# Reordering the first chunk of a three-layer interaction kernel

## The edit

All of it concerns chunk 0. The squares of the rest of stages 0, 1 and 2 move from VectorE to ScalarE, with a semaphore of their own. ScalarE copies the first operands of stage 1's pairs into PSUM in slot 6, and VectorE reads them there. The low splits of o0 move: stage 1's from slot 10 to slot 9 on VectorE, where within a slot the split stands ahead of the slot's multiply-adds; stage 0's high split now stands ahead of the third part of w1 on ScalarE. One low part of w1 (8) moves from GpSimd to VectorE's slot 4. VectorE's low parts of w0 move from slot 33 to 30, with w0r first. Two of four filling matmuls ahead of group 0 go.

```diff
--- before.py
+++ after.py
@@ -60,8 +60,7 @@
 ACT_FORMS = ({34: (1, 0), 39: (1, 1)}, {11: (0, 2), 24: (1, 0), 36: (1, 1)})
 PE_G = 1
 PE_LAYER2 = {15 + n: range(5 * n, min(5 * n + 5, F)) for n in range(8)}
-DVE_FIRST = {5: tuple((1, t) for t in range(NZ)), 10: ((2, 0), (2, 1)), 11: ((2, 2),), 13: ((2, 3), (2, 4)),
-             14: ((2, 5), (2, 6))}
+DVE_FIRST = {5: tuple((1, t) for t in range(NT)), 10: ((2, 0), (2, 1)), 11: ((2, 2),), 13: ((2, 3), (2, 4)), 14: ((2, 5),)}
 PE_FIRST = {9: tuple((1, t) for t in range(NZ)), 12: ((2, 0), (2, 1)), 13: ((2, 2),), 14: ((2, 3),), 15: ((2, 4),),
             16: ((2, 5), (2, 6))}
 DVE_FIRST.update({24 + t: ((3, t),) for t in range(NT)})
@@ -70,13 +69,15 @@
 FINE = (0, 1, 2, 3, 4, 5)
 ACT_FINE = ({38: 0, 39: 1}, {7: 2, 9: 3, 18: 4, 22: 5, 30: 0, 37: 1})
 DVE_FINE = ({39: 0}, {2: 1, 10: 2, 13: 3, 21: 4, 25: 5, 33: 0})
-SPLIT_FIRST = {10: 1, 18: 2}
-ACT_W0, DVE_W0 = 22, 33
+ACT_SPLIT, DVE_SPLIT = {10: 1, 18: 2}, {9: 1, 18: 2}
+ACT_SQUARES = {7: 1, 13: 2}
+ACT_FORM0 = 6
+ACT_W0, DVE_W0 = 22, 30
 ACT_O0 = 3 * NQ + 3
 DVE_O0 = 3 * NQ + 5
 ACT_Y2 = 23
 ACT_WEIGHTS = {0: (3,), 1: (4, 5, 6), 2: (7,), 3: (8, 9)}
-DVE_WEIGHTS = {2: 6, 5: 9}
+DVE_WEIGHTS = {2: 6, 4: 8, 5: 9}
 ACT_SUM = 5
 ACT_COPY = 3
 ACT_X = (22, 25)
@@ -87,7 +88,7 @@
 
 def made(st, t):
 
-    return min(st, LEAD + 1) * NZ + max(st - LEAD - 1, 0) * NT + t + 1
+    return st * NT + t + 1
 
 
 def fine(st, t):
@@ -246,6 +247,7 @@
         w0_ready, w1h_ready, b2_ready = sem("w0_ready"), sem("w1h_ready"), sem("b2_ready")
         w1l_ready = [sem(f"w1l_ready{q}") for q in range(NW)]
         z_ready, z_used = sem("z_ready"), sem("z_used")
+        zs_ready, xf_ready = sem("zs_ready"), sem("xf_ready")
         o0h_ready, o0l_ready = sem("o0h_ready"), sem("o0l_ready")
         p_ready, mac_done, t_ready, pool_done = sem("p_ready"), sem("mac_done"), sem("t_ready"), sem("pool_done")
         t0_ready = sem("t0_ready")
@@ -352,7 +354,7 @@
             pool.memset(xe[:, :, 0, :, F:FX].bitcast(f32), 1.0).then_inc(xd_set, 1)
             pool.memset(xe[:, :, 1, :, F:FX].bitcast(f32), 0.0).then_inc(xd_set, 1)
             pool.memset(xd[:, :, :, :, :, :].bitcast(f32), 0.0).then_inc(xd_set, 1)
-            for q in (1, 3, 5, 7, 8):
+            for q in (1, 3, 5, 7):
                 low_weights(pool, q)
 
             def low_rest(c, sums):
@@ -445,8 +447,7 @@
 
                 c = st - LEAD
                 act.wait_ge(xa_in[k], 16 * c)
-                if c > 2 or k:
-                    act.wait_ge(z_ready, made(st, 2 * k - 1) if k else made(st - 1, NT - 1))
+                act.wait_ge(z_ready, made(st, 2 * k - 1) if k else made(st - 1, NT - 1))
                 act.activation(xa_p[:, :], xa[:, k, :], ACT.Copy).then_inc(xa_ready, 1)
 
             def high_pairs(st, t):
@@ -512,18 +513,33 @@
                 n = BATCHES[k] * GB
                 act.activation(y2[:, 0:n], y2_p[:, 0:n], ACT.Identity, bias=b2x[:, 0:1]).then_inc(y2_ready, 1)
 
-            for q in range(3):
+            def square_rest(st):
+
+                c, a, e = STAGES[st]
+                at = slice(a // S, e // S)
+                act.wait_ge(rest_in[st], 16)
+                act.activation(zb0[:, at, :], xb0[:, at, :], ACT.Square).then_inc(zs_ready, 1)
+
+            square_rest(0)
+            for q in range(2):
                 high_weights(q)
             act.wait_ge(bias_in, 32)
             split_o0(0)
+            high_weights(2)
             for c in range(NCH):
                 act.wait_ge(xn_in[c % 2], (c // 2 + 1) * 16)
                 for slot in range(SLOTS):
                     b, q = c * BPC + slot // NQ, slot % NQ
                     if slot == ACT_Y2 and c * BPC in ENDS:
                         finish_y2(ENDS.index(c * BPC))
-                    if c == 0 and slot in SPLIT_FIRST:
-                        split_o0(SPLIT_FIRST[slot])
+                    if c == 0 and slot == ACT_FORM0:
+                        act.wait_ge(first_in[1], 32)
+                        act.activation(xa_p[:, 0:FORMS * S].rearrange("p (k s) -> p k s", s=S), xa[:, :, S:2 * S], ACT.Copy)\
+                           .then_inc(xf_ready, 1)
+                    if c == 0 and slot in ACT_SPLIT:
+                        split_o0(ACT_SPLIT[slot])
+                    if c == 0 and slot in ACT_SQUARES:
+                        square_rest(ACT_SQUARES[slot])
                     if c == 0 and slot in ACT_WEIGHTS:
                         for k in ACT_WEIGHTS[slot]:
                             high_weights(k)
@@ -575,11 +591,8 @@
                     dve.wait_ge(ahead_in, 32)
                 if c == 0 and t == (0 if st else 2):
                     dve.wait_ge(first_in[st], 32)
-                if t == NT:
-                    dve.wait_ge(rest_in[st], 16)
-                    at = slice(a // S, e // S)
-                    dve.tensor_tensor(zb0[:, at, :], xb0[:, at, :], xb0[:, at, :], ALU.mult).then_inc(z_ready, 1)
-                    return
+                if st == 1 and t == 0:
+                    dve.wait_ge(xf_ready, 1)
                 if c:
                     dve.wait_ge(xs_in[t], 16 * c)
                 if c == 1 and t % 2 == 0:
@@ -593,6 +606,8 @@
                     else:
                         dve.wait_ge(z_used, used(*user))
                 of = xa[:, t // 2, a:e] if c < 2 else xa_p[:, :]
+                if st == 1:
+                    of = xa_p[:, t // 2 * S:t // 2 * S + S]
                 dve.tensor_tensor(z[:, v % ZR, 0:e - a], of, xs[:, t, a:e], ALU.mult)\
                    .then_inc(z_ready, 1)
 
@@ -643,7 +658,7 @@
             pair_weights(2, 4)
             make_pairs(0, 2)
             pair_weights(4, NZ)
-            for t in range(3, NZ):
+            for t in range(3, NT):
                 make_pairs(0, t)
             low_weights(dve, 0)
             dve.wait_ge(bias_in, 32)
@@ -658,17 +673,17 @@
                     if c == 0:
                         if slot == DVE_W0:
                             dve.wait_ge(w0h_ready, 1 + len(FINE))
+                            dve.tensor_tensor(w0r[RH:RH + REST, :], w0s[RH:RH + REST, NT, :],
+                                              w0r[RH:RH + REST, :].bitcast(f32), ALU.subtract).then_inc(w0r_ready, 1)
                             for k, t in enumerate(FINE):
                                 dve.tensor_tensor(w0fl[:, k, :], w0s[:, t, :], w0fh[:, k, :].bitcast(f32), ALU.subtract)\
                                    .then_inc(w0f_ready, 1)
-                            dve.tensor_tensor(w0r[RH:RH + REST, :], w0s[RH:RH + REST, NT, :],
-                                              w0r[RH:RH + REST, :].bitcast(f32), ALU.subtract).then_inc(w0r_ready, 1)
                         if slot in DVE_WEIGHTS:
                             low_weights(dve, DVE_WEIGHTS[slot])
                         for st, t in DVE_FIRST.get(slot, ()):
                             make_pairs(st, t)
-                        if slot in SPLIT_FIRST:
-                            split_low(SPLIT_FIRST[slot])
+                        if slot in DVE_SPLIT:
+                            split_low(DVE_SPLIT[slot])
                     elif slot in DVE_PAIRS and c + 1 < NCH:
                         make_pairs(LEAD + c + 1, DVE_PAIRS[slot])
                     if slot in DVE_AHEAD[c > 0] and c + 2 < NCH:
@@ -725,7 +740,10 @@
                     pe.matmul(o0_p[:, a:e], w0fl[:, k, :], zfh[:, n, a:e], start=False, stop=False)
                     pe.matmul(o0_p[:, a:e], w0fh[:, k, :], zfl[:, n, a:e], start=False, stop=False).then_inc(z_used, 1)
                     return
-                pe.wait_ge(z_ready, made(st, t))
+                if t == NT:
+                    pe.wait_ge(zs_ready, st + 1)
+                else:
+                    pe.wait_ge(z_ready, made(st, t))
                 if t == 0 and st:
                     pe.wait_ge(o0l_ready, st)
                 at, rows = (w0s[:, t, :], z[:, v % ZR, 0:e - a]) if t < NT else (w0s[0:REST, t, :], zb0[:, a // S:e // S, :])
@@ -811,7 +829,7 @@
                 layer0(0, t)
                 if t == 1:
                     keep_clock(*idle, 6)
-            keep_clock(*idle, 4)
+            keep_clock(*idle, 2)
             for c in range(NCH):
                 for slot in range(SLOTS):
                     b, q = c * BPC + slot // NQ, slot % NQ
```

## The program it belongs to

```python
def _cin_forward(x, weights, biases):
    x0 = x; xk = x                      # x: (1024, 39, 16) float32
    fields = [39, 128, 128, 128]; outs = []
    for idx, s in enumerate([128, 128, 128]):
        fk = fields[idx]
        w = weights[idx].reshape(39, fk, s)
        out = jnp.einsum('bid,bjd,ijs->bsd', x0, xk, w) + biases[idx][None, :, None]
        outs.append(out)
        xk = out
    return jnp.sum(jnp.concatenate(outs[1:], axis=1), axis=-1)
```

## Baseline

| what | us |
|---|---|
| median of three runs | 1173.55 (1173.46 to 1173.84) |
| the profiled execution, its own time | 1173.43 |
| its span in the profile | 1171.6 |
| TensorE matmuls busy | 1154.7 (99%) |
| VectorE busy | 1057.3 (90%) |
| ScalarE busy | 891.8 (76%) |
| GpSimd busy | 931.3 (79%) |
| chain that ended last | TensorE 97%, VectorE 1%, DMA 1%, issue 1% |

### One profiled run, no edit

How to read it: one execution, slowest core, us unless ns; L and a number is a source line. 1 busy time by engine, 2 the same in 40 slices (tenths; PEclk the granted TensorE clock), 3 DMA queues, 4 the chain that set the end, 5 groups by cost and what they waited for, 6 DMA issues and landing times.

```text
span 1171.6 us, 21250 instructions
## 1 busy us (share of the span) xinstructions
PE 1154.7 (99%) x5191; PEld 945.9 (81%) x5191; DVE 1057.3 (90%) x3263; ACT 891.8 (76%) x2847; POOL 931.3 (79%) x967
## 2 busy tenths in 40 slices
PE   6999999999999999999999999999999999999998
PEld 4778888888888788888888888788888888888787
DVE  6799999999999299999999999399999999999476
ACT  4588888888888288888888888288888888888374
POOL 5578888888888288888888888288888888888375
PEclk9899999999999999999999999999999999999999
DMA  7432323233322223222333231223222332221000
GB/s 214 157 107 69 95 85 137 91 95 90 95 68 54 74 68 101 68 66 91 94 91 95 70 94 42 87 68 84 59 89 93 92 94 75 90 82 55 7 12 3
DMA packets 95392, 96.71 MB, mean 83 GB/s; under 512 B 42944, under 2 KB 56816, under 8 KB 95140
## 3 DMA queue, kind: packets, MB, share of 16 engines
q1 hardware_dynamic: 94116, 94.30, 26.8%
q10 hardware_dynamic: 1152, 1.06, 0.3%
HBM read 89.03 MB, written 1.05 MB: 77 GB/s over the span
## 4 chain that ended last, share of the span: by engine, by line
PE 97%; DVE 1%; DMA 1%; issue 1%; SPq 0%; ACT 0%; DVEq 0%
PE p L767 25%; PE p L768 25%; PE p L769 25%; PE p L799 5%; PE o_p L724 4%; PE o_p L725 4%; PE o_p L726 4%; PE p L786 2%; PE p L782 2%; PE p L783 2%; PE o_p L733 1%; DMA gs<-w 1%; PE o_p L715 1%; PE p L837 0%; DVE acc L631 0%
## 5 line engine op out<-in xcount | busy, mean ns | idle before, releaser
L631 DVE SCALAR_TENSOR_TENSOR acc<-p,xn,acc 128x128 f32<-128x128 f32 x2564 | 714.5, 342 | 75.7 <-PE p L769 67.5
L478 ACT ACTIVATE tm<-p,xn 128x128 f32<-128x128 f32 x2044 | 587.3, 380 | 178.3 <-PE p L769 173.2
L767 PE MATMUL p<-w1h,o0h 128*128 128x512 f32 (+1 forms) x1280 | 507.4, 396 | 4.8 <-issue 4.4
L768 PE MATMUL p<-w1l,o0h 128*128 128x512 f32 (+1 forms) x1280 | 498.8, 390 | 0.0
L769 PE MATMUL p<-w1h,o0l 128*128 128x512 f32 (+1 forms) x1280 | 498.8, 390 | 0.0
L398 POOL TENSOR_TENSOR su<-su,tm 128x512 f32<-128x512 f32 x255 | 346.7, 1360 | 122.1 <-ACT tm L478 49.6
L767 PEld LDWEIGHTS p<-w1h,o0h 128*128 128x128 f32 x1280 | 241.0, 188 | 56.3 <-issue 6.6
L769 PEld LDWEIGHTS p<-w1h,o0l 128*128 128x128 f32 x1280 | 240.9, 188 | 52.3
L768 PEld LDWEIGHTS p<-w1l,o0h 128*128 128x128 f32 x1280 | 241.0, 188 | 48.4 <-issue 1.2
L386 POOL TENSOR_TENSOR su<-tm 128x512 f32<-128x512 f32 x128 | 166.9, 1304 | 41.2 <-ACT tm L478 41.0
L613 DVE TENSOR_TENSOR zfl<-z,zfh 128x512 fp32r<-128x512 f32 x180 | 169.2, 940 | 0.0
(11 more groups left out here) (61 smaller groups left out, 877.5 us busy)
## 6 DMA issues: line engine op xcount, KB each, us to landing
xs<-xp SPq DMA_DIRECT2D x187, 256.0 KB, 3.9
xa<-xq SPq DMA_DIRECT2D x93, 256.0 KB, 2.9
xd<-xe SPq DMA_DIRECT2D x256, 20.0 KB, 1.9
xb<-xr SPq DMA_DIRECT2D x31, 152.0 KB
w2s<-w SPq DMA_DIRECT2D x1, 2496.0 KB, 10.3
xn<-xt SPq DMA_DIRECT2D x31, 78.0 KB, 2.1
gs<-w SPq DMA_DIRECT2D x9, 256.0 KB, 6.0
xs<-xp SPq DMA_DIRECT2D x1, 768.0 KB, 6.2
```

The lines of the kernel that those rows point to most:

```text
L478: mul = act.activation(tm[:, k, S * j:S * j + S], p_p[BANK["p", g]][:, S * j:S * j + S], ACT.Copy, scale=xn[:, b // BPC % 2, b % BPC, i:i ...
L631: dve.scalar_tensor_tensor(out=dst, in0=src, scalar=xn[:, b // BPC % 2, b % BPC, i:i + 1], in1=dst if n >= 2 else t0[:, :] if n else b1row ...
L767: pe.matmul(dst, high, wh, start=True, stop=False)
L768: pe.matmul(dst, high, wl, start=False, stop=False)
```

## Timing with the edit

New time over old: 0.9946, so faster.

The changed kernel takes 1167.24 us (median of six runs, 1166.21 to 1168.05) against 1173.55 us (median of six, 1172.79 to 1174.20). The ratio is 0.9946, with a 95% interval of 0.9933 to 0.9959: 6.3 us faster. The six executions do not all run alike: in three, TensorE's mean granted clock over the span was 0.999 and they took 1167.57 to 1168.05 us; in the other three it was 1.000 and they took 1166.21 to 1166.92 us. The profiled execution is the slowest of the first three (1168.05 us, span 1166.3 us).

A forecast was written before the change was run, and what follows sets the result against it. TensorE was taken to bound the kernel, at 97% of the chain that ended last. Group 10's earlier start (4.3 us), the clock (2.6) and w0r (1.3) sum to 8.2 us, less half a us: 1165.8 us, range 1163.8 to 1169.0.

The forecast's parts named there:

- The pairs: VectorE ahead of group 10: with first operands in PSUM, six pairs take about 2 us instead of 3.75, 1.7 saved.
- The square: VectorE ahead of group 10: the 1.34 us square leaves this engine, 1.3 us saved.
- the split ahead of multiply-adds and pairs: VectorE ahead of group 10: the low split passes three multiply-adds (0.8 us) and two pairs (0.6 us).
- The start: VectorE ahead of the pairs: the additional low part costs about 0.8 us, group 0's earlier start gives about 0.7 back.
- The clock: TensorE from group 10: with the gap at two or three us the clock should hold, giving back about 2.6 us.
- The wait for w0r: TensorE waited 1.3 us for VectorE's w0r; taken three slots earlier, ahead of six low parts, it should be in time.
- The half us taken off: Slots 10 to 20: VectorE has about as much work as TensorE has time, so half a us comes off the sum.
- the way to group 10: VectorE's chain in the gap in front of group 10: net of its savings and costs, group 10 starts some 4.3 us earlier.

## Afterwards

### Why the prediction was right, and which of its terms were off

The main cause of the 6.3 us is the one that was forecast: VectorE's work in front of group 10 (a group is three matmuls for up to four fields; the groups are numbered through, ten to a block of 128 columns; 1279 is the last) was shortened, and TensorE stood less. In the traces group 10 starts at 26.68 instead of 30.31 us, 3.63 of the 5.34 us by which the last group comes earlier. With only the squares on ScalarE, the pairs' first operands in PSUM and the low splits moved, and all other parts of the change put back, the kernel took 1168.62 us against 1173.80 us before, ratio 0.9957 (0.9942 to 0.9972), where the whole change has 0.9946. Because TensorE is busy 99% of the span and the traces keep their distance of 5.34 us from group 60 to the last one, nothing that chunk 0 won was lost after it.

- **The pairs (1.7 us forecast, by reading their first operands from PSUM).** They won 1.80 us, though the last three now wait 0.54 us for TensorE to free a buffer. With the operands back in SBUF alone, the six pairs took 3.73 us again and the kernel 1170.03 us. GpSimd was at work in that stretch; pairs with one operand in PSUM are not slowed by it. The Trainium skill says why in "SBUF — State Buffer", section "Who interferes with whom": a VectorE instruction with two inputs in SBUF contends with a GpSimd instruction that reads SBUF, one with at most one, outside the 2-port modes, does not. This case's trace agrees, by 3.73 against 1.95 us from the first pair's start to the last one's end.
- **The square (1.3) and the split ahead of multiply-adds and pairs (0.8 and 0.6).** The traces show 1.27, 0.77 and 0.67 us. With the low split alone moved back, group 10 started 1.37 us later and the kernel took 1168.63 us (0.9958 of the kernel before on the same chip).
- **The start (0.7 back for 0.8 paid).** Read along VectorE's program, this term was mis-sized: VectorE began the pairs 0.87 us later than before, not 0.1. The additional low part of w1 took 1.35 us, the earlier start had brought VectorE only 0.20 us shortly before it, and the low part behind it was 0.30 us shorter. Group 0 did start earlier, by 0.34 to 0.70 us in the six traces with this start, and in the changed kernel group 8 was still 0.32 us ahead. But the low part that group 9 needs now stood behind the additional one: group 9 waited 0.76 us for it and came 0.52 us late. With the early split, the two matmuls left out and the additional low part put back together with the later changes, group 9 followed group 8 by 0.77 us, as before, instead of 1.61, but the last three pairs then waited 0.81 us for TensorE instead of 0.54, and group 10 started at 26.42 us, where four traces with these moves have 26.40 to 26.68 us. So the moves brought group 10 nothing, and part of what kept it from coming the forecast 4.3 us earlier is this wait for TensorE, which the forecast did not have.
- **The clock (2.6 us forecast, on the condition that it holds).** The forecast had the clock hold if the gap in front of group 10 shrank to two or three us. From the end of group 9 to group 10 it shrank from 7.66 to 3.42 us, and at that length the clock held in some executions and not in others: this step failed in half of them. In the profiled execution the granted clock was 0.80 between 22.7 and 30.3 us; only 1.10 us came back between groups 10 and 14. Three of six executions show a mean clock of 1.000 and are about 1.3 us faster on the mean than the other three (1166.5 against 1167.9 us). With three filling matmuls, whose results are not used, ahead of group 10 the clock stayed at 1.00 in every execution, group 14 came another 1.62 us earlier, and the kernel took 1166.22 us. So the size was right (1.10 and 1.62 are 2.72 us), and the condition was not safe. In the Trainium skill's "TensorE: Matmul & The Clock Gate", Part 1, the throttled clock is the default and activity releases it; the trace agrees in direction, with 1.00 where the gap was filled and 0.80 where it was not.
- **The wait for w0r, VectorE's low part of the rest rows of w0 (1.3 us forecast).** It went, and group 34 gained 1.53 us. But 0.89 us of that was given back by group 60, so that it is worth 0.64 us.
- **The half us taken off.** The amount was too small and the reason wrong; that it helped the sum was luck. The prediction put it down to a VectorE without time to spare in slots 10 to 20; between groups 14 and 33 nothing was lost (4.73 and 4.70 us ahead). The loss came from group 34 on: the six low parts of w0, moved three slots forward along with w0r, took 2.59 instead of 1.29 us there, on a VectorE that was 100% busy from 54 to 60 us. With w0r early and the six back in slot 33 they took 1.29 us, and groups 34 to 60 took 21.37 us, as before, instead of 22.26: the give-back was gone in the trace. That kernel, with the filling matmuls, took 1165.44 us, 0.9934 of the kernel before on the same chip, where the filling matmuls alone had 0.9936; the medians do not resolve the 0.89 us.

The forecast of 1165.8 us was thus 1.4 us too low: the clock fell in half of the executions, the start gave less, and the low parts cost more than was taken off. Between the two traces the clock brought 1.53 us less than forecast, the way to group 10 0.67 less and w0r 0.66 less, against the half us set aside; the median is better than that, since in half of the executions the clock held.

### What to carry to other kernels

Where TensorE is the bound, follow the chain that ends in front of its longest gap, on the engine that ends last, and count what stands in that engine's program ahead of the one instruction that is waited for: moving it past three multiply-adds and two pairs won 1.44 us, about as much as the faster pairs (1.80). When two things are moved together because one was late, move only the late one: in the traces, w0r alone kept the 0.9 us that its six neighbours gave back. A gap that has been shortened is not closed; look at the granted clock behind it, over several executions, before counting the clock as won.

### What the runs showed of the hardware

The price of two SBUF operands beside GpSimd was larger than expected. These are the pairs in the changed kernel (from one line of the program; shortest, median and longest in ns, first and last start in us):

```profile
L611 DVE TENSOR_TENSOR z<-xa_p,xs x186: 274/674/692, 22.3 to 1095.6; 128x512 f32<-128x512 f32 x180, 128x128 f32<-128x128 f32 x6
L611 DVE TENSOR_TENSOR z<-xa,xs x18: 283/416/1759, 5.0 to 49.5; 128x128 f32<-128x128 f32 x6, 128x256 f32<-128x256 f32 x6, 128x512 f32<-128x512 f32 x6
```

With one operand in PSUM, no pair of 512 columns took longer than 692 ns, over the whole kernel; with both in SBUF one took 1759 ns. The same six subtractions (w0's low parts, both operands in SBUF) took 2.59 us with GpSimd at work beside them and 1.29 us with GpSimd idle. With the operands of the 128-column pairs back in SBUF, three of the six took 573, 1354 and 1351 ns, each until about 0.15 us after a GpSimd instruction had ended, and the three between them 278 or 279 ns: an operation of this kind could cost what was left of the GpSimd instruction that ran beside it.

Also unexpected was that one kernel, with the same program and data, shows a fall of the clock in some executions and none in others: three of six for the changed kernel, and two of four each with the low parts of w0 put back and with the low split put back. The length of the gap does not tell them apart: from the end of group 9 to group 10 it was 3.42 us in the changed kernel's trace, where the clock fell, and 3.42 us with the low parts of w0 put back, where it held. In the kernel before, with its gap of 7.66 us in front of group 10, the mean clock was 0.997 in the profiled execution.
